# Two-layer graph network on one core: key rows gathered in every visit, and a shift moved from GpSimd to VectorE

## The diff under test

The pair j = 1 has its key rows gathered by GpSimd in even visits too; the buffer of gathered keys and its semaphore are doubled, one for even and one for odd visits. The addition of the last shift (`rowb[:, 3, :]`) to the result's residual moves from GpSimd in the fused stage to VectorE in the last stage. A semaphore of a branch that does not run with these inputs is renamed and left out here.

```diff
-            kg = cut([2, KW])
+            kg = cut([2, 2, KW])
...
-            k_ready, k_used, kg_in = sem("key_rows_ready"), sem("scores_ready"), sem("keys_gathered")
+            k_ready, k_used, kg_in = sem("key_rows_ready"), sem("scores_ready"), [sem(f"keys_gathered{u}") for u in range(2)]
...
             def gathered(v, j):
-                return v % 2 == 1 and j == 1
+                return j == 1
...
                         if t == 3 and v >= 1 and out_of(v - 1) is not None:
                             residual(out_of(v - 1))
-                        if t == 5 and before(v):
-                            shift_result(before(v) - 1)
...
                         pool.indirect_dma_start(
-                            out=kg[:, t % 2, :], out_offset=None, in_=kf_tab,
+                            out=kg[:, v % 2, t % 2, :], out_offset=None, in_=kf_tab,
                             in_offset=bass.IndirectOffsetOnAxis(ap=dsti[:, v * T + t:v * T + t + 1], axis=0)
-                        ).then_inc(kg_in, 16)
+                        ).then_inc(kg_in[v % 2], 16)
...
-                def shift_result(m):
-                    pool.wait_ge(h1_ready, m + 1)
-                    nc.gpsimd.tensor_tensor(x_of(m), x_of(m), rowb[:, 3, :], ALU.add)
-
                 for v in range(G):
                     gather(v)
                 for m in range(LASTM, NBLK):
                     residual(m)
-                for m in range(LASTM - 1, NBLK):
-                    shift_result(m)
...
-                    return kg if gathered(v, j) else ps[:, bank:bank + 2, 0:KW]
+                    return kg[:, v % 2, :, :] if gathered(v, j) else ps[:, bank:bank + 2, 0:KW]
...
                         if gathered(v, j):
-                            dve.wait_ge(kg_in, 32 * (v // 2) + 32)
+                            dve.wait_ge(kg_in[v % 2], 32 * (v // 2) + 32)
...
                     dve.wait_ge(loop_psum, nth(m) + 1)
                     own.did(nc.vector.tensor_tensor(h_m, ps[0:P, 1, 0:D], rowb[:, 1, :], ALU.add))
+                    own.did(nc.vector.tensor_tensor(xs[:, m * D:(m + 1) * D], xs[:, m * D:(m + 1) * D], rowb[:, 3, :], ALU.add))
                     own.wait()
```

More of the change, by code:

```diff
@@ L1624, in program @@
             o_ready, out_sem = sem("result_ready"), [sem(f"result_out{n}") for n in range(2)]
-            general_over = sem("general_over")
             cut = carve()
@@ L1711, in _ @@
                     general1_sync(sp)
-                    sp.sem_inc(general_over, 1)
+                    sp.sem_inc(special_over, 2)
                 def store(v):
@@ L1748, in _ @@
                     general1_gpsimd(pool)
-                    pool.wait_ge(general_over, 1)
+                    pool.wait_ge(special_over, 4)
                 for v in range(G):
@@ L1763, in _ @@
                 with act.If(flag(act, GENERAL)):
-                    act.wait_ge(general_over, 1)
+                    act.wait_ge(special_over, 4)
                 def take(v):
@@ L1796, in _ @@
                     general1_tensor(pe)
-                    pe.wait_ge(general_over, 1)
+                    pe.wait_ge(special_over, 4)
                 def turn(m):
@@ L1849, in _ @@
                     general1_vector(dve)
-                    dve.wait_ge(general_over, 1)
+                    dve.wait_ge(special_over, 4)
                 own = Steps(dve, sem("edge1_dve"))
```

## The computation

```python
def layer0(triplet_h, src, dst, ...):          # N=3125, D=256, H=8
    h = layernorm(triplet_h, ln_attn_g, ln_attn_b)
    qkv = (h @ Wqkv + bqkv).reshape(n, 3, H, DH)
    q, k, v = qkv[:, 0] * SCALE, qkv[:, 1], qkv[:, 2]
    scores = einsum('ehd,ehd->eh', q[src], k[dst])
    m = segment_max(scores, dst); e = exp(scores - m[dst])
    sa = e / segment_sum(e, dst)[dst]
    agg = segment_sum((v[src] * sa[:, :, None]).reshape(-1, D), dst)
    x = triplet_h + agg
    y = layernorm(x, ln_res_g, ln_res_b)
    return x + gelu(y @ W_in + b_in) @ W_out + b_out

def layer1(node_feats, src, dst, edge_types, ...):   # 8 relations, 4 bases
    h_all = einsum('ni,rio->nro', node_feats, einsum('rb,bio->rio', comp, basis))
    agg = segment_sum(h_all[src, edge_types], dst)
    h = gelu(agg + node_feats @ loop_w + h_bias + node_feats)
    return (h - mean) * rsqrt(var + eps) * ln_gamma + ln_beta

h = relu(plain_layernorm(x)); x = x + layer0(h, ...)
h = relu(plain_layernorm(x)); x = x + layer1(h, ...)
```

## Where the time went without the edit

| | before |
|---|---|
| median of 3 runs | 1543.55 us (1542.3 to 1547.52) |
| profiled execution, time | 1542.87 us |
| its span | 1541.0 us |
| TensorE matmul busy | 1144.9 us (74%) |
| VectorE busy | 911.3 us (59%) |
| GpSimd busy | 943.1 us (61%) |
| ScalarE busy | 453.3 us (29%) |
| granted TensorE clock, mean | 0.87 |

### One profiled run, no edit

One profiled execution on the slowest core, in us unless ns is written; L12 is line 12 of the kernel. 1 busy time (PEld: TensorE's weight loads), 2 busy tenths in 40 slices (PEclk: granted clock), 3 DMA queues, 4 the chain that ended last, 5 costly groups with the idle time before them and its releaser, 6 DMA issues. The chain is left out here.

```text
span 1541.0 us, 18360 instructions
## 1 busy us (share of the span) xinstructions
PE 1144.9 (74%) x5319; PEld 845.8 (55%) x5319; DVE 911.3 (59%) x2801; ACT 453.3 (29%) x1150; POOL 943.1 (61%) x1008
## 2 busy tenths in 40 slices
PE   5775659999999999999999984555556555546554
PEld 2443447777777777777777751333444344334333
DVE  4665567888788788888878741122444244344344
ACT  4553114445444544544544431000000000000000
POOL 1655666667666766766666211666767666667661
PEclk9997789999999999999999997777677768768767
DMA  7658676777777777767677311334344334344332
GB/s 217 180 160 279 198 223 194 229 260 232 246 238 241 243 227 257 220 223 256 218 235 234 106 62 61 101 106 120 114 121 121 109 113 116 110 119 119 110 113 63
DMA packets 142977, 265.55 MB, mean 172 GB/s; under 512 B 41594, under 2 KB 89828, under 8 KB 139930
## 3 DMA queue, kind: packets, MB, share of 16 engines
q0 software_dynamic: 52480, 160.68, 35.0%
q1 hardware_dynamic: 89434, 102.48, 20.1%
q10 hardware_dynamic: 960, 1.18, 0.2%
HBM read 199.25 MB, written 65.01 MB: 171 GB/s over the span
## 5 line engine op out<-in xcount | busy, mean ns | idle before, releaser
L1114 POOL DMA_INDIRECT arena<-qv_tab,srcs x392 | 390.2, 996 | 215.1 <-PE ps L1336 116.5
L1756 POOL DMA_INDIRECT arena<-h_all,typs x392 | 376.6, 961 | 209.3 <-issue 136.9
L1820 PE MATMUL ps<-arena 128*128 128x256 f32 x784 | 250.9, 480 | 109.2 <-DMA arena<-h_all,typs 48.9
L1820 PEld LDWEIGHTS ps<-arena 128*128 128x128 f32 x784 | 186.1, 245 | 169.7 <-DMA arena<-h_all,typs 39.7
L1336 PE MATMUL ps<-arena 128*128 128x264 f32 x784 | 216.8, 405 | 46.2 <-DVE arena L1502 40.8
L1393 PE MATMUL ps<-wrel,arena 128*128 128x512 f32 x400 | 187.1, 593 | 2.4 <-ACT arena L1213 1.7
L1336 PEld LDWEIGHTS ps<-arena 128*128 128x128 f32 x784 | 140.4, 195 | 85.9 <-DVE arena L1502 52.0
L1502 DVE TENSOR_TENSOR arena<-arena 128x512 f32<-128x512 f32 x196 | 144.0, 735 | 45.2 <-ACT arena L1181 40.9
L1325 PE MATMUL ps<-arena 128*128 128x264 bf16 x1032 | 146.2, 284 | 13.3 <-DMA arena<-k_tab 12.5
L1325 PEld LDWEIGHTS ps<-arena 128*128 128x128 bf16 x1032 | 126.9, 145 | 49.0 <-issue 37.3
L1873 DVE TENSOR_TENSOR arena<-ps,rowb 128x256 f32<-128x256 f32 x25 | 10.6, 424 | 221.4 <-remote 169.2
(11 more groups left out here) (166 smaller groups left out, 1566.2 us busy)
## 6 DMA issues: line engine op xcount, KB each, us to landing
h_all<-arena SPq DMA_DIRECT2D x23, 1024.0 KB
arena<-dst SPq DMA_DIRECT2D x49, 256.0 KB
rel<-arena SPq DMA_DIRECT2D x77, 128.0 KB
arena<-k_tab SPq DMA_DIRECT2D x49, 198.0 KB
att<-arena SPq DMA_DIRECT2D x52, 132.0 KB, 5.6
qv_tab<-arena SPq DMA_DIRECT2D x25, 256.0 KB, 3.1
arena<-qv_tab,srcs POOLq DMA_INDIRECT x392
arena<-h_all,typs POOLq DMA_INDIRECT x392
```

The costliest lines, as they stand in the source:

```text
L1114: pool.indirect_dma_start(out=rowbuf[:, u * T + t, 0:2 * D], out_offset=None, in_=qv_tab, in_offset=bass.IndirectOffsetOnAxis(ap=srcs[:, v ...
L1756: pool.indirect_dma_start(out=rowbuf[:, u * T + t, :], out_offset=None, in_=h_all[0:N * R, :], in_offset=bass.IndirectOffsetOnAxis(ap=typs ...
L1820: last = nc.tensor.matmul(ps[:, 6 + u, 0:D], ind[:, u, t, :], rowbuf[:, u * T + t, :], start=(t == 0), stop=(v == 0 and t == T - 1))
```

## On the chip

Slower: a run takes 5.2% more time than it did.

| | before | after |
|---|---|---|
| median of 10 runs each | 1544.37 us (1542.3 to 1552.72) | 1626.96 us (1617.39 to 1633.38) |
| ratio, 95% interval | | 1.0522 (1.0493 to 1.055) |
| span of the profiled execution | 1541.0 us | 1619.9 us |
| granted TensorE clock, mean | 0.87 | 0.853 |

The kernel became 5.2% slower. The page of after: its span and busy times, then groups (busy time, mean ns of one, idle time of the engine ahead of them and what ended it).

The account below looks back on a forecast made before the run. The prediction took TensorE to set the pace in the steady fused stage. Its sum, 13 - 2 - 5, meant about 6 to 8 us less: 1537 us, range 1523 to 1552 us.

Parts of the forecast that it names:

- TensorE sets the pace: Steady fused stage: TensorE busy 97.35 of 100 us; dropping a 0.67 us matmul block in roughly 20 even visits saves 13 us.
- GpSimd's added 1.7 us in a pair of visits: Fused stage: two key gathers more, the shift's addition less; free in the steady part, about 2 us in the first visits.
- 25 additions on VectorE in the last stage: Last stage: about 0.43 us each in the chain to the copy of h1; 11 us fully on the path, half counted, 5 us.
- The strongest way to the other side: Even visits: key gathers delay row gathers, VectorE waits; the 13 us are lost, all 11 us show, about 1557 us.

## Looking back

### Why the prediction was wrong

It forecast 1537 us, about 7 us less; the change costs 5.2%, some 79 us in the profiled executions, all of it in the fused stage.

**The main cause is GpSimd's added work in the fused stage.** In each pair of visits its in-order queue got two more indirect gathers, 0.95 us and a 0.30 us gap each, 2.5 us together. With two unused gathers added to the kernel before, and TensorE's work left as it was, it took 1620.81 us, a ratio of 1.0433 (1.0352 to 1.0514); with unused gathers of 32 bytes a row 1.0419 (1.0352 to 1.0486); with 2.4 us of plain additions by GpSimd and no gather more 1.036 (1.0329 to 1.0391). So it needs neither the use of the gathered keys, nor their bytes, nor a gather more. The pair of visits went from 29.5 to 33.0 us, and there are 24.5 pairs.

Step by step:

- *TensorE sets the pace; six matmuls less in an even visit give 13 us.* This step failed. TensorE was busy 97.35 of 100 us in the fused stage, but with just these matmuls left out, and no gather added, the kernel took 0.9992 (0.9968 to 1.0017) of its time: the term was 0, not 13 us. The freed time turned into idle time (95.37 busy), and a pair still took 29.6 us. The Trainium skill, "Perfetto Trace Analysis", section "Identifying the Most-Contended Engine", says that the matmul busy share is no good measure of how close TensorE is to its roofline, and names the use of its arithmetic (MFU) and the weight loads' busy share instead. The trace agrees: the weight loads' share was 74.52 of 100 us.
- *GpSimd's added 1.7 us in a pair of visits lies within an idle share of a third and costs nothing in the steady part, about 2 us in the first visits.* This step failed, and it is the main error. GpSimd's 68 busy of 100 us leave out the 0.30 us gap behind nearly every gather: of the 520 us between 300 and 820, 57.8 + 11.0 us were such gaps. What was left, 91.0 us or about 5 us in a pair, was waiting for TensorE's sums, which free a buffer for the next rows. After the change GpSimd waited 100.5 us in the same stretch although it had more to do. Its idle time was not spare. The first visits cost more than 2 us too: GpSimd's first residual addition started at 226.3 us before and at 235.9 us after.
- *25 additions on VectorE in the last stage cost 5 us.* This term was too large; they cost nothing that shows: the shift moved alone gave 1.0013 (0.9994 to 1.0033), and from the last row gather of the fused stage to the end the kernel takes 683.9 us, where it took 683.7. The idle time that was read there as GpSimd's waiting for TensorE was for the most part the gap between gathers, 136.9 of 209.3 us in the group of before:

```profile
L1756 POOL DMA_INDIRECT arena<-h_all,typs x392 | 376.6, 961 | 209.3 <-issue 136.9
```

- *The strongest way to the other side: VectorE waits for rows held up behind the key gathers, 1557 us.* The direction and the place, GpSimd's queue in the fused stage, were right, the mechanism is not borne out, and the price was too small by 70 us. Between 300 and 820 us of after, a pair's second row gather ends on GpSimd, by the timeline, 13.6 us or more before VectorE multiplies these rows; when the rows land the timeline doesn't say. And with the key gathers of even visits put behind all row gathers of their visit the kernel got worse, 1.0902 (1.0852 to 1.0952).

How the added work reaches the other engines shows in a pair of visits of after. From its timeline (in brackets the idle time ahead and its releaser):

```profile
509.63 1.88 PE L1385 MATMUL ps<-wrel,arena 128*128 128x512 f32 x4
...
510.81 0.42 DVE L1530 TENSOR_TENSOR xs<-xs,ps 128x256 f32<-128x256 f32 x1 [3.29 <-remote]
511.10 0.94 POOL L1127 DMA_INDIRECT arena<-kf_tab,dsti  x1 [0.30 <-issue]
...
512.35 1.09 POOL L1127 DMA_INDIRECT arena<-kf_tab,dsti  x1 [0.30 <-issue]
514.45 0.69 DVE L1559 TENSOR_TENSOR arena<-arena,ps 128x512 f32<-128x512 f32 x1 [1.83 <-remote]
...
515.11 0.60 ACT L1212 ACTIVATE arena<-ps 128x512 f32<-128x512 f32 x1 [7.25 <-remote]
...
515.49 0.95 POOL L1114 DMA_INDIRECT arena<-qv_tab,srcs  x1 [2.05 <-remote]
...
515.76 2.73 PE L1385 MATMUL ps<-wrel,arena 128*128 128x512 f32 x4 [2.81 <-ACT arena L1212]
```

The message matmuls end by the records at 511.5; ScalarE takes their result at 515.1, after 7.25 us of waiting, and TensorE stands still for 2.81 us until ScalarE has freed the bank. GpSimd had ten gathers in a row there, ended at 513.4, and went on at 515.5; VectorE, ScalarE and GpSimd go on within about a microsecond of each other. In the same place of before ScalarE follows at once:

```profile
509.75 1.88 PE L1393 MATMUL ps<-wrel,arena 128*128 128x512 f32 x4
...
511.66 0.60 ACT L1220 ACTIVATE arena<-ps 128x512 f32<-128x512 f32 x1 [3.43 <-issue]
```

So the longer period goes with results of TensorE that are taken late. VectorE's own work did not grow: between 300 and 820 us it was busy 435.81 us in 17.6 pairs before and 381.62 us in 15.75 pairs after, 24.7 and 24.2 us for a pair. **Why the results are taken late is not settled.** The ends of matmuls are modelled in these records, so a result that came late and one that was seen late look alike.

Two explanations are left, and the runs don't tell them apart. One is GpSimd's time by itself; the other is that long runs of gathers, one behind the other without a wait, go with late results, whatever made them long. Between 300 and 820 us the kernel before, the one with only the shift moved and the one without those six matmuls have no run of more than six gathers; the slower ones, those with 32-byte gathers and with memsets aside, have 11 to 16 of eight or more: 11 with the unused whole rows, 15 in the kernel after, 16 with the plain additions. With a break of 1.82 us in the run VectorE's wait for the feed-forward result fell from 58.3 to 14.3 us in 520, but a new run of ten gathers followed the break and the late taking stood behind that one, at 1.0507 (1.0464 to 1.0551) of the time before. No run lengthened GpSimd's work and kept its runs of gathers short. Neither explanation gives the sizes. That GpSimd's time alone decides, microsecond for microsecond, isn't borne out: that break cost nothing, and the shift taken off GpSimd, 0.76 us in a pair, gave nothing. And the number of long runs does not follow the loss: the kernel with the even visits' key gathers put last has 12 of eight or more, at 1.0902 of the time.

What the runs do show is that 2.4 or 2.5 us more on GpSimd in the middle of an even visit lengthens the pair by 2.5 to 3.3 us, with gathers or with additions, while neither TensorE's relief of six matmuls nor GpSimd's of 0.76 us shortens it. That the loop of visits goes through both engines is the reading that fits; no run shows it by itself.

### What to carry to other kernels

An engine's idle time counts as spare only if what ends it would not come later too: GpSimd's waits here ended with TensorE's sums, and they moved out when GpSimd got more to do. A busy share of 97% does not show the limit either; take the work away in a run of its own and see whether the period follows, before paying for the relief with time on another engine. Of an engine that issues gathers, count the gaps between them as work, and read the price of a change from the period of the loop, by counts of one repeated instruction in a fixed stretch.

### What the runs showed of the hardware

- The price of an indirect gather to GpSimd's queue is independent of its bytes as far as the time shows it: 1.0419 with 32 bytes a row, 1.0433 with whole rows. The Trainium skill, "Perfetto Trace Analysis", section "DMA Instruction — SWDGE (GPSIMD)", says that the recorded end of such an instruction is the end of writing its descriptors, not of moving the data; the two ratios agree with that.
- After TensorE's idle time its clock fell. Three stretches of after, through the wait shown above:

```profile
505.50:511.50 6.00, 6.00 (x30) 4.54 (x29) 1.36 (x4) 1.50 (x3) 4.47 (x6) 1.00 0.94 306
511.50:515.70 4.20, 1.45 (x13) 0.97 (x10) 2.27 (x6) 0.59 (x2) 1.85 (x3) 1.00 0.49 148
515.70:521.00 5.30, 5.24 (x14) 3.18 (x15) 4.85 (x20) 2.45 (x7) 2.17 (x3) 0.68 0.52 173
```

  TensorE was busy 1.45 of 4.20 us, and the granted clock in the next 5.30 us was 0.68, partly at 1.2 instead of 2.4 GHz; the next four message matmuls took 2.73 us where the four before the wait took 1.88. It follows the wait and is not needed for the loss: with the unused gathers a pair took 32.4 us at a clock of 1.00.
